# In a mixture-of-experts slot: the gate product first, then the transposes of the slot in front, then the up product, with silu released by the gate alone

**Profile.** How to read it: one execution, slowest core, us unless ns; L and a number is a source line. 1 busy time by engine, 2 the same in 40 slices (tenths; PEclk the granted TensorE clock), 3 DMA queues, 4 the chain that set the end, 5 groups by cost and what they waited for, 6 DMA issues and landing times.

```text
span 1045.6 us, 22579 instructions
## 1 busy us (share of the span) xinstructions
PE 1006.0 (96%) x7451; PEld 618.8 (59%) x7452; DVE 549.9 (53%) x1448; ACT 552.5 (53%) x779; POOL 315.2 (30%) x422
## 2 busy tenths in 40 slices
PE   4999999899999999999999999999999999989997
PEld 3566666455565566666666666666666666655554
DVE  6788887377676666563333333333333333454454
ACT  3777777443555554445555555555555555433332
POOL 1000002000787410024444444444444544230000
PEclk8999999999999999999999999999999999999998
DMA  6476677614254533125444444445444444482211
GB/s 177 157 235 232 222 230 238 216 47 159 49 150 130 125 119 108 52 63 84 85 81 80 81 87 83 80 80 85 85 81 80 82 88 71 70 283 69 72 60 41
DMA packets 67033, 120.69 MB, mean 115 GB/s; under 512 B 13608, under 2 KB 23992, under 8 KB 66456
## 3 DMA queue, kind: packets, MB, share of 16 engines
q0 software_dynamic: 19216, 46.31, 23.8%
q1 hardware_dynamic: 47768, 73.70, 22.3%
HBM read 75.93 MB, written 52.71 MB: 123 GB/s over the span
## 4 chain that ended last, share of the span: by engine, by line
PE 69%; DVE 15%; DMA 9%; ACT 4%; SPq 2%; issue 2%; POOL 0%; DVEq 0%; ACTq 0%
PE ps L1291 26%; PE ps L1345 21%; PE ps L1298 14%; DMA wu<-in_x_dram 5%; PE ps L1323 4%; PE ps L1179 3%; DVE wg L804 1%; DMA wd<-in_L_ffn_We_down_dram 1%; DVE small L765 1%; PE ps L1172 1%; DVE h L810 1%; DVE act L1112 1%; DVE wd L844 1%; ACT a L747 1%; DVE fsm L765 1%
## 5 line engine op out<-in xcount | busy, mean ns | idle before, releaser
L1291 PE MATMUL ps<-wg,ht 128*128 (+2 forms) x1080 | 325.2, 314 | 4.1 <-DMA ht<-ht_dram 4.1
L1291 PE MATMUL ps<-wu,ht 128*128 (+2 forms) x1080 | 325.1, 313 | 0.0
L1345 PE MATMUL ps<-wd,at 128*128 128x512 f16 (+2 forms) x1183 | 279.0, 380 | 5.3 <-ACT at L734 5.3
L1112 DVE SCALAR_TENSOR_TENSOR act<-ps,cu,act 128x352 f32<-128x352 f32 (+2 forms) x135 | 78.8, 584 | 354.5 <-ACT act L741 354.4
L1345 PEld LDWEIGHTS ps<-wd,at 128*128 128x128 f16 (+1 forms) x1183 | 112.9, 98 | 132.1 <-issue 10.5
L747 ACT ACTIVATE a<-act,fsm 128x352 f16<-128x352 f32 (+2 forms) x135 | 78.8, 584 | 181.6 <-DVE fsm L781 181.6
L734 ACT ACTIVATE at<-ps 128x768 f16<-128x768 f16 x135 | 109.4, 810 | 120.9 <-PE ps L1323 120.6
L1298 PE MATMUL ps<-wg,ht 128*128 (+2 forms) x540 | 163.0, 313 | 0.0
L1298 PE MATMUL ps<-wu,ht 128*128 (+2 forms) x540 | 163.0, 312 | 0.0
L1291 PEld LDWEIGHTS ps<-wg,ht 128*128 128x128 f16 x1080 | 105.9, 98 | 60.8 <-DMA ht<-ht_dram 4.6
L1291 PEld LDWEIGHTS ps<-wu,ht 128*128 128x128 f16 x1080 | 106.0, 98 | 56.0 <-issue 0.8
(11 more groups left out here) (198 smaller groups left out, 1080.0 us busy)
## 6 DMA issues: line engine op xcount, KB each, us to landing
wu<-in_x_dram SPq DMA_DIRECT2D x32, 256.0 KB, 4.4
h_dram<-h SPq DMA_DIRECT2D x32, 256.0 KB, 2.4
ht_dram<-hturn SPq DMA_DIRECT2D x32, 256.0 KB, 2.7
ht<-ht_dram SPq DMA_DIRECT2D x32, 256.0 KB, 3.3
acc<-in_x_dram SPq DMA_DIRECT2D x21, 256.0 KB, 2.8
sum_dram<-acc SPq DMA_DIRECT2D x21, 256.0 KB, 2.5
out_dram<-sum_dram POOLq DMA_DIRECT2D x21, 256.0 KB, 7.8
sum_dram<-in_x_dram POOLq DMA_DIRECT2D x12, 256.0 KB, 6.7
```

Source lines behind the costliest of these rows:

```text
L1112: V.scalar_tensor_tensor(out=act[:, w_], in0=p_u[s.par][:, w_], scalar=col(cu, s.n), in1=act[:, w_], op0=ALU.mult, op1=ALU.mult).then_inc( ...
L1291: pe.matmul(dst[s.par][:, 0:s.width], ht[:, s.hpar, HI, k, :], weights(w, s, e, k, wh), start=(k == 0 and wh == HI), stop=False)
L1345: mm = pe.matmul(p_y[prev.par], at[0:rows, prev.par, a_, k, :], weights(wd, prev, e, k, b_)[0:rows], start=(m == 0), stop=(m == len(parts) ...
```

**Old kernel.**

- median of 3 runs: 1042.95 us (1042.66 to 1043.49)
- profiled execution: 1047.41 us, span 1045.6 us
- PE busy: 1006.0 us (96%), 7451 matmuls
- PEld busy: 618.8 us (59%)
- DVE busy: 549.9 us (53%)
- ACT busy: 552.5 us (53%)
- POOL busy: 315.2 us (30%)
- PE in 550 to 850 us (routed slots): busy 300.0 of 300.00 us
- PE in 215 to 450 us (shared slots with weight splitting): 8.0 us idle before L1345 and L1323
- mean granted TensorE clock: 0.989 of full

**Reference program.**

```python
h = x @ W.T + adapter(x)
shared = silu(h @ Ws_gate) * (h @ Ws_up) @ Ws_down
topk_vals, topk_idx = top_k(softmax(h @ W_router), 2)
e_out = silu(h @ We_gate[e]) * (h @ We_up[e]) @ We_down[e]      # for each expert e
routed = sum over the token's two experts of topk_val * e_out
out = x + routed + shared
```

**Change tried.** The 24 matmuls of a slot are regrouped. `gate` makes all twelve matmuls of the gate product (HI*HI, HI*LO, LO*HI for each contraction tile) and signals a new semaphore `s_gate`; `up` makes the twelve of the up product and signals `s_gu`. The transposes of the slot in front stand between them. ScalarE's silu waits for `s_gate` in place of `s_gu`; VectorE's multiplication waits for `s_silu` and `s_gu`. The wait for the up bank to be free (`s_a`) moves ahead of `up`.

```diff
@@ scalar, in slot
                 if s:
-                    a.wait_ge(s_gu, s.n + 1)
+                    a.wait_ge(s_gate, s.n + 1)
@@ vector, in slot
                     v.wait_ge(s_silu, n)
+                    v.wait_ge(s_gu, n)
@@ tensor
-            def gate_up_high(s, e):
+            def product(w, dst, s, e):
+
+                for k in range(KD):
+                    for a_, wh in ((HI, HI), (HI, LO), (LO, HI)):
+                        mm = pe.matmul(dst[s.par][:, 0:s.width], ht[:, s.hpar, a_, k, :], weights(w, s, e, k, wh),
+                                       start=(k == 0 and a_ == wh), stop=(k == KD - 1 and a_ == LO))
+                return mm
+
+            def gate(s, e):
...
                 if s.c >= 2:
                     pe.wait_ge(s_silu, s.n - 1)
+                product(wg, p_g, s, e).then_inc(s_gate, 1)
+
+            def up(s, e):
+
+                if s.c >= 2:
                     pe.wait_ge(s_a, s.n - 1)
-                for k in range(KD):
-                    for wh in (HI, LO):
-                        for w, dst in ((wg, p_g), (wu, p_u)):
-                            pe.matmul(dst[s.par][:, 0:s.width], ht[:, s.hpar, HI, k, :], weights(w, s, e, k, wh),
-                                      start=(k == 0 and wh == HI), stop=False)
-
-            def gate_up_low(s, e):
-
-                for k in range(KD):
-                    for w, dst in ((wg, p_g), (wu, p_u)):
-                        mm = pe.matmul(dst[s.par][:, 0:s.width], ht[:, s.hpar, LO, k, :], weights(w, s, e, k, HI),
-                                       start=False, stop=(k == KD - 1))
-                mm.then_inc(s_gu, 1)
+                product(wu, p_u, s, e).then_inc(s_gu, 1)
@@ tensor, in slot
                     if s.c:
-                        gate_up_high(s, e)
+                        gate(s, e)
...
                 if s and s.c:
-                    gate_up_low(s, e)
+                    up(s, e)
```

More of the change, by code:

```diff
@@ L239, in adaln_moe_kernel @@
         s_ix, s_fth, s_fht = sems("s_ix", "s_fth", "s_fht")
-        s_gu, s_silu, s_a = sems("s_gu", "s_silu", "s_a")
+        s_gate, s_gu, s_silu, s_a = sems("s_gate", "s_gu", "s_silu", "s_a")
         s_amx, s_aex, s_aiv, s_asc, s_cy = sems("s_amx", "s_aex", "s_aiv", "s_asc", "s_cy")
@@ L1353, in _ @@
             pe.wait_ge(s_wfree, 6)
-            gate_up_high(Slot(0), None)
-            gate_up_low(Slot(0), None)
+            gate(Slot(0), None)
+            up(Slot(0), None)
             transpose_h(T - 1)
```

**After the run.** The kernel now needs 0.52% less time.

The changed kernel takes 1038.67 us (median of 20 runs, 1034.23 to 1044.34), the kernel before 1043.75 us in 20 runs beside them. The ratio is 0.9948 with a 95% interval of 0.9933 to 0.9963: faster by 0.52%, which is 5.4 us (3.9 to 7.0). The interval belongs to this ratio; the two medians lie 5.1 us apart. The forecast was 1041.3 us, range 1038.8 to 1043.6. The profiled execution has a span of 1038.2 us against 1045.6; one execution holds chance of its own, so its 7.4 us are not the gain.

What follows compares the result with a forecast made beforehand. The prediction took TensorE to bound the slots where the change acts. From 1042.95 us it took 0.55 for the very last slot and 1.1 for waits for the copy `at`, giving 1041.3 us, range 1038.8 to 1043.6.

Steps and rivals of the forecast that it cites:

- TensorE's stream has no holes in the routed slots, so these slots, and most shared ones, keep their length: Routed and most shared slots: the same 24 matmuls are only reordered, 0.149 us each, so no change in length.
- The tightest slot has 0.05 us to spare: Tightest kind of slot: the a16 chain's last step ends at 1032.69 us, the transposes start at 1032.74.
- The earlier silu cancels the four matmuls taken from the chain's cover, and no new wait opens: Before the transposes: cover falls by 0.60 us, the a16 chain ends about 0.55 to 0.65 us earlier; no new wait.
- The tail: Very last slot, with no next gate in front of the transposes: the a16 wait shrinks, 0.55 us off the end.
- The listed waits for the copy: TensorE's 5.3 us of waits for `at`: twelve matmuls cover instead of eight, at most 1.8 us won, 1.1 counted.
- The way to a slower kernel: Weight-splitting slots: VectorE is held by that, each loses up to 0.6 us; five and nothing won give 1045.9 us.

**Why the prediction had the right sign and less than half the gain.**

**Main cause, missed.** The change gave 5.4 us (3.9 to 7.0), and the piece shown by experiment is 3.05 us in the routed slots, for which the prediction counted nothing. There the eight matmuls behind the transposes gave 1.19 us of cover. The copy of the transposes into `at` (0.81 us), its semaphore and the register instructions of TensorE's queue behind it ended about 0.05 us later than that cover. So in every second slot the down product started 0.05 us late, and in the other slots the transposes behind the down product came up to 0.05 us late (up to 0.12 in the first few). Together this was 0.09 us per pair of slots in the mean. Twelve matmuls cover it. The traces of four runs show that. With eight matmuls behind the transposes again (and silu early) the stage took 419.9 us as before (419.4), and with ten 416.3. With the new order but silu held back it took 416.3, so the early silu has no part in it. In the old kernel with the copy halved to 0.49 us and nothing else changed it took 416.3 as well. It is the stage times that isolate this cause, not the whole-kernel times: those of the runs with eight matmuls (0.9928 of the time before), ten (0.9944) and the halved copy (0.9944) can't be told from that of the full change (0.9948).

**The step that failed** was "TensorE's stream has no holes in the routed slots, so these slots, and most shared ones, keep their length": a term of nothing where 3.05 us lay, and 1.19 us more in the last shared slots. It rested on the even spacing inside the sixteen and the eight matmuls (0.149 us each), and the profile had PE busy for 300 of 300 us. But the delay lies between the groups and not inside them. A matmul's row is 0.31 us long and the next starts 0.149 us after it, so a delay of 0.05 us is painted over by the row in front. The profile before told of it in two places that the prediction did not use: the weight loads of the down product were idle 10.5 us by "issue" over the span, and the down product of nine matmuls took 2.00 us in one slot of the chain and 1.95 in the next. The chain of waits of the kernel before, two slots in a row:

```profile
703.81 2.00 PE ps L1345 x9
...
710.18 1.95 PE ps L1345 x9
```

and of the kernel after:

```profile
704.61 1.94 PE ps L1347 x9
...
710.92 1.94 PE ps L1347 x9
```

The Trainium skill gives a reason in "Perfetto Trace Analysis", section "Tensor Engine Instruction (MATMUL, LD_WEIGHTS)": the profiler estimates the end time of a TensorE instruction instead of observing it, so the duration is a model and not a measurement. The trace agrees in that the starts hold the delay (6.41 us from one down product to the next before, 6.31 after) and the busy time doesn't (100% in both).

**"The tightest slot has 0.05 us to spare": misread.** In a wide shared slot the a16 chain, which is the work of ScalarE and VectorE from silu to the a16 that the transposes read, ended at 1032.69 us and the transposes started at 1032.74. That was no slack but the wait's release: the transposes themselves were late. A slot of the same shape earlier in that stage, kernel before:

```profile
1009.11 0.30 PE L1291 MATMUL ps<-wu,ht 128*128 128x320 f16 x1
...
1009.35 0.34 PEld L1323 LDWEIGHTS ps<-ident,a 128*128 128x128 f16 x6 [0.28 <-DVE a L1124]
1009.36 0.51 PE L1323 MATMUL ps<-ident,a 128*128 128x128 f16 x6
...
1010.84 0.55 PEld L1345 LDWEIGHTS ps<-wd,at 128*128 128x128 f16 x4 [0.22 <-issue]
```

A matmul with 320 columns takes 0.136 us of the array (sixteen take 2.17 us in the chain of waits), so the transposes were due at 1009.25 and came at 1009.36. With the 0.05 us of the copy these slots had 0.15 us to win, and over the last shared slots (118 to 133) the change won 1.19 us (87.28 to 86.09), again not in the sum. The halved copy alone won 0.42 of them.

**"The earlier silu cancels the four matmuls taken from the chain's cover, and no new wait opens": right in the steady stages, wrong at the start.** TensorE's listed wait for the a16 chain was 6.5 us before and 8.1 after, though it fell by 0.50 in the very last slot. It grew by 1.02 us in slot 0. Of that 0.54 are the four matmuls, which the run with the silu held back shows alone (9.69 us from the first gate matmul to the down product, against 9.15 before); in the kernel after, the silu of slot 0 also starts 0.47 us later (4.57 us behind that matmul against 4.10), behind another copy of ScalarE. In slot 2 it grew by another 0.54 us. With the new order but silu held back the kernel took 1055.1 us, 0.92% slower than before. The same cancelling has a price: with silu early but 16 matmuls still ahead of the transposes, the four slots that wait most for the chain (5, 7, 9, 12) took 25.8 us instead of 27.9. That is 2.1 of the 3.6 us that it lost in the routed slots; slot 2 gave 0.5 us and slots 18 and 24, where a weight load is waited for, 1.7. The kernel reached 0.9928 (0.9905 to 0.9951), and the intervals don't part it from the full change (0.9933 to 0.9963).

**The tail: right.** 0.55 us were forecast and 0.50 measured between the last two down products (5.17 to 4.67). Behind them the last product ran in part at the lower granted clock in both traces and took 0.47 us longer after, which is not the change's.

**The listed waits for the copy: the number about right, partly by luck.** At most 1.8 us were counted and 1.1 entered; they fell by 2.0 us, from 5.3 to 3.3. Of that, 0.5 us are slot 1, and they came back as the 0.54 us that the transposes of slot 2 waited longer. Another 0.2 us are slot 24. The other 1.2 us are slot 18, where ScalarE stood at a weight load. It stood for 2.4 us before and less in every other run, also in the one with the old order, so how much of this is the change is not settled.

**The way to a slower kernel** (VectorE held by weight splitting, up to 0.6 us lost in such slots) took place only in small: slots 5, 7, 9 and 12 took 0.35 us more together. In all four VectorE began the multiplication 1.4 to 2.5 us after the silu had ended, because it was busy with other work: that of the routing in slots 5, 7 and 9, and a weight in slot 12. Slot 12 of the kernel after:

```profile
272.47 0.57 ACT L741 ACTIVATE act<-ps,cg 128x384 f32<-128x384 f32 x1
...
273.91 1.68 DVE L844 SCALAR_TENSOR_TENSOR wg<-wg,small 128x1408 f16<-128x1408 f32 x1
...
275.50 0.61 DVE L1113 SCALAR_TENSOR_TENSOR act<-ps,cu,act 128x384 f32<-128x384 f32 x1
```

Sum of what is read from the two traces from slot 0's first gate matmul on, without the two rows of the clock: 3.05 + 1.19 + 0.50 won, 1.02 lost in slot 0, and 1.09 won in slots 0 to 43, a part of it unsettled (slot 18). That is 4.8 us, within the measured 3.9 to 7.0. The forecast had 1.65.

**What to carry to other kernels.**

A row of matmuls that is busy without a gap doesn't say that the stream is full. Take the distance between the starts of the same matmul in successive rounds, compare it with matmuls times their spacing, and look at the idle time of the weight loads, "issue" included: here 0.09 us in every pair of slots made 3 us. And where one engine's copy stands between two groups of TensorE, count the register and wait instructions of TensorE's own queue behind the copy; two more independent matmuls in between (0.3 us) were all that it took.

**What the runs showed of the hardware.**

Alternating two PSUM banks or staying in one for twelve matmuls made no difference: 0.149 us from start to start for 352 columns in both. Between the end of a copy and the first weight load that depends on it lay 0.22 us (601.82 to 602.04) where TensorE's queue had two register instructions to do, and 0.14 us (608.18 to 608.32) where it had one. One row of the granted clock also differs between executions of the same code: 0.91 and 0.94 in the first 60 us of the two traces, ahead of anything that was changed.

```profile
0.00:60.00 60.00, 45.10 (x363) 29.70 (x365) 42.34 (x100) 35.37 (x43) 6.63 (x22) 0.91 0.58 174
```
```profile
0.00:60.00 60.00, 44.95 (x368) 29.46 (x370) 43.46 (x100) 36.44 (x44) 6.63 (x22) 0.94 0.58 179
```
